# Value products of two attention steps issued together, and one bank rotation for maxima and side pieces

### Which function is being tuned?

```python
def sn_dense(x, W, u, sigma_param):           # weight divided by its estimated norm
    v = W @ u;  v = v / norm(v)
    u2 = W.T @ v;  u2 = u2 / norm(u2)
    return x @ (sigma_param[0] / einsum('c,cd,d->', v, W, u2) * W)

q, k, v = split_heads(sn_dense(batch, W_qkv, u_qkv, sigma_qkv))
att = einsum('bhqd,bhkd->bhqk', q, k) * hd ** -0.5
att = where(causal == 0, big_neg, att)
att = softmax(att)
a = sn_dense(merge_heads(einsum('bhqk,bhkd->bhqd', att, v)), W_proj, u_proj, sigma_proj)
x = layernorm(batch + a)
x_dq = clip(x / input_scale, -448, 448).astype(float8_e4m3fn) * input_scale
x = layernorm(x + x_dq @ (weight_fp8 * weight_scale).T + bias)
```

### What does the change do?

At an odd step the value products of the steps three back and two back are issued one after the other; at an even step there are none. Side pieces and maxima both name all four banks and so share one rotation (`M_BANK` also sets the number of `masked` buffers, now four). The costs by which maxima are spread no longer count the value products, the value events carry no cost, and the first `shift` event comes two maxima earlier.

```diff
--- before.py
+++ after.py
@@ -251,8 +251,8 @@
 SPREAD_AT = 5
 S_BANKS = 3
 BANKS = 4
-X_BANK = (0,)
-M_BANK = (1, 2, 3)
+X_BANK = (0, 1, 2, 3)
+M_BANK = (0, 1, 2, 3)
 ALL_BANKS = (0, 1, 2, 3)
 COLS = 256
 BETWEEN = 0.95
@@ -329,7 +329,7 @@
 
     out = [Event("max", 1, i, 0, MAXIMA[i][2] * (MAXIMA[i][4] + 100) / 960, M_BANK) for i in range(len(MAXIMA))]
     out[0].first = out[MAXIMA_LATE].first = True
-    out.insert(MAXIMA_LATE + 6, Event("shift", 1, 1, 0, 0.3, M_BANK))
+    out.insert(MAXIMA_LATE + 4, Event("shift", 1, 1, 0, 0.3, M_BANK))
     out.insert(MAXIMA_LATE + 3, Event("out", 0, 1, 0, 0.9, M_BANK))
     out.insert(14, Event("shift", 0, 0, 0, 0.3, M_BANK))
     out.insert(8, Event("out", -1, 0, 0, 0.9, M_BANK))
@@ -344,7 +344,7 @@
         e.u += u
     jobs_cost = sum(e.cost for e in todo)
     todo = [e for e in todo if not (e.u < u and first) and not (e.u > u and last)]
-    steps_cost = sum(8 * step_columns(s)[1] / 2400 + 0.4 + BETWEEN for s in range(NS))
+    steps_cost = sum(4 * step_columns(s)[1] / 2400 + 0.2 + BETWEEN for s in range(NS))
     jobs_spent = steps_spent = 0.0
     halves = [sum(e.kind == "max" and MAXIMA[e.x][0] < HT for e in todo),
               sum(e.kind == "max" and MAXIMA[e.x][0] >= HT for e in todo)]
@@ -380,16 +380,15 @@
             lay_jobs()
             if h == 1:
                 out.append(Event("gap", u, 0))
-                if s >= LAG or not first:
-                    behind = (s - LAG) % NS
-                    du = 0 if s >= LAG else -1
-                    cost = 4 * step_columns(behind)[1] / 2400 + 0.2
-                    out.append(Event("values", u + du, behind, 0, cost))
-                    for c in range(2):
-                        if behind == LAST[c]:
-                            out.append(Event("evacuate", u + du, c))
-                            evacuated_at[u + du, c] = len(out)
-                steps_spent += 4 * cols / 2400 + 0.2
+                if s % 2 and (s > LAG or not first):
+                    for lag in (LAG + 1, LAG):
+                        behind = (s - lag) % NS
+                        du = 0 if s >= lag else -1
+                        out.append(Event("values", u + du, behind))
+                        for c in range(2):
+                            if behind == LAST[c]:
+                                out.append(Event("evacuate", u + du, c))
+                                evacuated_at[u + du, c] = len(out)
         out.append(Event("gap", u, 1))
         steps_spent += BETWEEN
     steps_spent = steps_cost + 1
```

### What does the profiler show before the change?

How to read it: one execution, slowest core, us unless ns; L and a number is a source line. 1 busy time by engine, 2 the same in 40 slices (tenths; PEclk the granted TensorE clock), 3 DMA queues, 4 the chain that set the end, 5 groups by cost and what they waited for, 6 DMA issues and landing times.

```text
span 2667.9 us, 51959 instructions
## 1 busy us (share of the span) xinstructions
PE 2490.2 (93%) x17044; PEld 1245.8 (47%) x17044; DVE 2042.1 (77%) x6827; ACT 1889.9 (71%) x4356; POOL 908.5 (34%) x1747
## 2 busy tenths in 40 slices
PE   4379999999999999999999999999999999999894
PEld 3234445445454544444454444445444544444333
DVE  2267788788887878888787888878788888889763
ACT  3156777777777777777777777777777777777673
POOL 1122233233433323343333334333333443324233
PEclk8799999999999999999999999999999999999997
DMA  2563664556556455655645565465556546554401
GB/s 75 102 116 79 112 128 68 132 104 113 107 104 139 71 131 102 117 107 104 136 75 131 98 125 103 101 136 79 131 95 135 96 98 136 80 122 66 94 17 60
DMA packets 266286, 275.26 MB, mean 103 GB/s; under 512 B 87329, under 2 KB 204194, under 8 KB 266018
## 3 DMA queue, kind: packets, MB, share of 16 engines
q1 hardware_dynamic: 266018, 271.93, 52.7%
HBM read 169.61 MB, written 100.66 MB: 101 GB/s over the span
## 4 chain that ended last, share of the span: by engine, by line
PE 71%; ACT 12%; DVE 9%; issue 3%; DMA 2%; SPq 1%; POOL 1%; ACTq 0%; DVEq 0%; POOLq 0%
PE a_pv L874 18%; PE a_s L855 17%; PE a_bank L887 14%; PE a_bank L920 6%; ACT a_probs L981 5%; DVE a_masked L1064 4%; PE a_bank L940 4%; PE a_bank L925 4%; PE a_bank L959 3%; ACT f_x L1018 2%; PE a_bank L903 2%; DVE p_left L1102 2%; PE a_bank L896 1%; ACT f_scaled L1023 1%; DMA p_x<-L_attn_batch 1%
## 5 line engine op out<-in xcount | busy, mean ns | idle before, releaser
L981 ACT ACTIVATE a_probs<-a_s 128x512 f32<-128x512 f32 (+3 forms) x3072 | 1405.7, 493 | 461.9 <-PE a_s L855 435.3
L1064 DVE CUSTOM_DVE_ANT_0 a_masked<-a_bank,w_causal 128x128 f32<-128x128 f32 (+3 forms) x2048 | 905.0, 485 | 160.9 <-PE a_bank L887 151.0
L855 PE MATMUL a_s<-a_q,a_k 99*128 99x512 bf16 (+3 forms) x3072 | 996.1, 330 | 10.3 <-ACT a_probs L981 5.6
L887 PE MATMUL a_bank<-a_k,a_q 96*128 96x512 bf16 (+3 forms) x3072 | 790.5, 327 | 36.8 <-DMA a_q<-scratch_qk 22.1
L1069 DVE TENSOR_REDUCE a_row_part<-a_bank 128x1 f32<-128x512 f32 x1024 | 666.8, 683 | 195.5 <-PE a_bank L887 192.6
L1171 POOL TENSOR_SCALAR_AFFINE_SELECT a_probs<-a_probs 128x512 f32<-128x512 f32 x512 | 327.6, 640 | 1077.1 <-ACT a_probs L981 1076.7
L874 PE MATMUL a_pv<-a_probs,a_v 128*32 128x512 f32 (+3 forms) x6144 | 655.6, 499 | 4.8 <-POOL a_probs L1171 3.5
L855 PEld LDWEIGHTS a_s<-a_q,a_k 99*128 99x128 bf16 x3072 | 290.6, 97 | 629.4 <-ACT a_probs L981 434.9
L887 PEld LDWEIGHTS a_bank<-a_k,a_q 96*128 96x128 bf16 x3072 | 290.9, 98 | 223.7 <-DVE a_row_max L1064 24.0
L920 PE MATMUL a_bank<-p_xt,w_qk 128*128 128x256 f32 x1024 | 272.0, 390 | 19.8 <-DVE p_left L1102 11.7
L1199 POOL TENSOR_TENSOR p_parts<-p_left,p_parts 128x256 bf16<-128x256 f32 x256 | 171.1, 670 | 320.2 <-ACT p_parts L1002 320.2
(11 more groups left out here) (101 smaller groups left out, 1957.8 us busy)
## 6 DMA issues: line engine op xcount, KB each, us to landing
scratch_qk<-p_parts SPq DMA_DIRECT2D x96, 512.0 KB, 4.4
a_k<-scratch_qk SPq DMA_DIRECT2D x384, 128.0 KB, 6.2
a_q<-scratch_qk SPq DMA_DIRECT2D x384, 128.0 KB, 6.8
p_x<-L_attn_batch SPq DMA_DIRECT2D x32, 512.0 KB, 4.0
scratch_v<-p_v SPq DMA_DIRECT2D x32, 512.0 KB, 3.5
a_vin<-scratch_v SPq DMA_DIRECT2D x64, 256.0 KB, 9.6
scratch_out<-a_out_n SPq DMA_DIRECT2D x128, 128.0 KB, 3.0
f_x<-L_attn_batch SPq DMA_DIRECT2D x32, 512.0 KB, 4.2
```

The lines of the kernel that those rows point to most:

```text
L855: nc.tensor.matmul(s_ps[(HG * s + h) % S_BANKS][:, 0:cols], k_stack[buf][0:STACK, h, kt * P:(kt + 1) * P], q_stack[buf][0:STACK, h, first: ...
L887: last = nc.tensor.matmul(into[:, i * n:(i + 1) * n], q_stack[buf][0:ROWS, h0 + i, qt * P:(qt + 1) * P], k_stack[buf][0:ROWS, h0 + i, k0:k ...
L981: nc.scalar.activation(probs[s % PROBS][:, h, 0:cols], s_ps[(HG * s + h) % S_BANKS][:, 0:cols], ACT.Exp, scale=SCALE).then_inc(exp_done, 1)
L1064: last = nc.vector.tensor_tensor_reduce(out=masked[job.bank][:, i * cols:(i + 1) * cols], in0=from_bank[:, i * cols:(i + 1) * cols], in1=W ...
```

### How long did it take before?

| | before |
|---|---|
| median of 3 runs | 2677.41 us (2670.54 to 2678.93) |
| profiled execution, own time | 2669.64 us |
| profiled execution, span | 2667.9 us |
| mean granted TensorE clock | 0.977 of full speed |
| TensorE matmul busy | 2490.2 us (93%) |
| VectorE busy | 2042.1 us (77%) |
| ScalarE busy | 1889.9 us (71%) |
| GpSimd busy | 908.5 us (34%) |
| TensorE's share of the chain that ended last | 71% |
| ScalarE's, VectorE's share of that chain | 12%, 9% |
| value matmuls (L874) | 6144 records, 655.6 us busy |

### What happened to the run time?

New time over old: 1.0234, so slower.

The changed kernel takes 2737.95 us (2736.78 to 2738.96) against 2675.92 us for the kernel before in the same session: 1.0234 times as long, with a 95% interval of 1.0216 to 1.0252. It is 62 us slower, above the range that was forecast.

A forecast was written before the change was run, and what follows sets the result against it. The prediction took TensorE to bound the stretch, provided VectorE and ScalarE keep up. From 2677 us it took off 92 us of switches and added 35 us of new waits: 2620 us, range 2585 to 2675 us.

The forecast's parts named there:

- TensorE bounds the stretch: Steady part, 1240 to 1400 us: TensorE busy 158.04 of 160 us, so shortening its stream shortens the kernel if VectorE and ScalarE keep up.
- A switch costs 0.24 us: TensorE entering and leaving the value products' column strips: 0.09 plus 0.15 us; 384 pairs each drop one switch, saving 92 us.
- Each pair brings about 0.1 us of new waits: After each pair, scores and maxima come denser to ScalarE and VectorE; estimated new TensorE waits, about 35 us in all.
- The shared rotation helps a little: Four banks shared by maxima and side pieces: small unsized gain, though maxima may stand behind a projection piece needing two readers.
- the sum: Whole kernel: 2677 us before, minus 92 us of switches, plus 35 us of new waits, giving 2620 us.
- The way to slower: After each pair, denser jobs meet full banks: 0.35 us of waits a pair, about 2719 us; slower by over 0.3%, chance 0.12.

### Why was the prediction wrong?

The prediction was 2620 us in a range of 2585 to 2675; the kernel takes 2738 us.

**Main cause.** TensorE's own work did become cheaper, by about 84 us, but all of it and 62 us more came back, almost all as waits (144 us more) and 8 us of it at a lower clock. Runs of the parts show two sources. First, the new rule of spreading: by itself it takes the kernel from 2675 to 2746 us, and with the value products' cost put back into it 2684 us. That cost is part of the estimated time by which side pieces (the projections and the rest of the layer) are dealt out; without it they go two at a time into steps 2 and 10 of a group and TensorE waits for their bank (idle before `p_qk` until `p_left` 75.7 us, against 26.2 us with the cost). Second, pairing itself: alone it makes the kernel 28 us slower (2703 us), as 110 us of new stalls stand against 84 us saved. A stall here is the time by which a piece of TensorE's work is longer, from its start to the next one's, than its usual shortest length (the tenth percentile). Sharing the banks, the third part, works the other way: it takes the new spreading from 2746 to 2718 us, and the paired kernel with it from 2817 to 2738 us. The parts don't add up (71 + 28 - 28 is 71, not 62), since each changes what the others find.

**TensorE bounds the stretch, so a shorter TensorE stream is a shorter kernel.** Half right. It was busy 158 of 160 us, and VectorE 130, but the condition put beside it, that the others keep up, was judged by averages. With TensorE's work unchanged, halving the columns of the exponentials and plain maxima made even the unpaired kernel faster (2650 against 2673 us), and the paired one by 47 us (2703 to 2656); halving the causal maxima too took 71 more (2585).

**A switch costs 0.24 us, 384 fewer save 92 us.** Mechanism and size were right. A pair of 512-column sets takes 1.85 us instead of 2.00, as forecast, and the 0.09 us ahead of a value set are paid once instead of twice. Over the 360 pairs of 60 groups TensorE's unhindered work fell by 84 us, 0.23 us a pair.

**Each pair brings about 0.1 us of new waits, 35 us in all.** This is the step that failed for the pair. With pairing alone the new stalls are 110 us over 360 pairs, 0.31 us each, and exceed the saving. The 0.1 us rested on the waits of TensorE's matmuls for exponentials, 5.6 us in all before. Small delays don't show in that row (the stalls before were 121 us), and it doesn't say how much slack there is for an uneven stream. The row of the score weight loads, which overlap a running matmul, said more: in the kernel before they waited for an exponential 673 times, 434.9 us in all, which suggests that ScalarE was often only just in time.

```profile
PEld a_s L855 <- ACT a_probs L981: 434.9, 673, 2.9
```

With pairing alone 145 of the 230 us of stalls lie in the last four of the eight scores after a pair: TensorE makes the fills of two steps without a break, and ScalarE, with about 490 ns for an exponential, and VectorE, with 485 ns for one head of a causal maximum and 683 ns for a plain one, fall behind until the banks are full. The lighter readers show that it is their time that counts: with two and with three kinds of reader halved, those 145 us shrank to 107 and 52. Stalls before scores rose the most by pairing alone (24 to 84 us), those before maxima from 36 to 74.

**The shared rotation helps a little, but maxima may stand behind side pieces.** Right in both directions. Maxima did wait for banks that side pieces held (66 of their 117 us of stalls in the full change), and still sharing wins 28 us unpaired and 79 us paired, more than "a little". Part of the 79 us is the clock: work at the lower clock cost 24 us with banks apart and 11 us with shared ones.

**What the sum left out.** The new costs in the spreading had no term at all, and alone they made the kernel 71 us slower; this is the other step that failed. They look like bookkeeping, since no instruction is added or taken away, but they set the order of the whole program, and they cost the most.

**The way to slower.** The prediction's strongest rival named full banks after a pair, with 0.35 us a pair and 2719 us. Its mechanism is what the runs of the pair showed, at 0.31 us a pair and 2703 us for pairing alone; that the full change ended within 20 us of 2719 us is in part luck, as 43 of its 62 us are there without pairs (2718 us with shared banks and new spreading). It had a chance of 0.12.

**Side effects.** The matmuls' waits for the load of `p_x` rose from 42.4 to 62.8 us, in 16 waits instead of 3, and blocks at the lower clock cost 11 us instead of 3. The first is as long (60.7 us) in the other kernel that pairs without the value products' cost, and 41 to 46 us in all the rest, so it takes both; it was not traced further. Whether the full change with the value cost kept would gain as the other two did (62 and 79 us) was not tried.

### What carries over to other kernels?

An engine that is 99% busy with its partners at 76% and 81%, as here, need not have slack behind it: count what the partners can take in the dense part between two long blocks, with the number of buffers there are, before joining such blocks. When a schedule is laid out by estimated costs, setting a cost to zero moves everything that is dealt out by the sum of these costs; count how many of each kind fall into each step before and after, which takes no chip. And judge a bundle of edits part by part, as one part here repaired what another had broken.

### What did the runs show of the hardware?

- The four strips of the array do run side by side: a set of four heads with 512 float32 columns takes 1.00 us. A full-width float32 matmul of 256 columns takes 0.43 us (`p_qk`, two of them in 0.86 us), so four of 512 columns one after another would take about 3.4 us, an estimate from these rows. The Trainium skill, "Trainium Kernel Development and Optimization", section Best Practices, warns that tiling TensorE speeds up the products but not the emptying of PSUM. Here, too, the emptying took the gain, though of the banks of scores, maxima and side pieces and not of the one that the strips fill.
- A hole can cost more than its length. In the changed kernel TensorE stood 2.20 us for a load, then worked for 1.5 us, and then the granted clock was 0.50, the lower of the two levels (1.2 GHz), for 3.4 us. Between 250 and 2450 us of that trace there are six holes over 2 us; the clock fell within 1.6 us of the end of four of them, and nowhere else. With the same pairs and spreading but banks apart, 12 of 14 falls came within 1.8 us of the end of a hole of 1.9 to 2.2 us, eight of them after a wait for a bank and four after one for a load. The kernel before has no hole over 1 us there, and no fall. A pair with the same columns as one that took 1.85 us took 3.50 us at that clock (1315.05 to 1318.55):

```profile
1313.47 0.63 PE L910 MATMUL a_bank<-w_ident,p_x 128*128 128x128 f32 x4 [2.20 <-DMA p_x<-L_attn_batch]
...
1315.05 3.57 PE L873 MATMUL a_pv<-a_probs,a_v 128*32 128x512 f32 x16
1318.55 0.50 PE L854 MATMUL a_s<-a_q,a_k 99*128 99x384 bf16 x2
```

```profile
1313.00:1315.00 2.00, 1.53 (x10) 0.97 (x10) 0.54 (x3) 0.87 (x3) 0.21 (x1) 1.00 0.25 68
1315.00:1316.00 1.00, 1.00 (x9) 0.30 (x12) 1.00 (x7) 0.49 (x2) 0.00 (x0) 0.50 0.56 144
...
1318.00:1319.00 1.00, 1.00 (x7) 0.32 (x4) 0.00 (x0) 0.07 (x1) 0.00 (x0) 0.79 0.00 0
```
